# Scatters and gathers that take turns on four semaphores

## The chip, the core and the metric

The kernel runs on one core of a Trainium2 chip. Its engines are PE (matrix products), DVE (vector work), ACT (activations), POOL (general work, and here the indirect DMAs) and SP (which issues the plain DMAs). The metric is the time of one execution on the device in microseconds (us). The kernel before takes 384.06 us, the median of three runs that lie between 383.12 and 384.25.

## The reference

The input x holds 2 batches of 2048 tokens of 128 numbers. Each token is normalised, and then goes through an attention and through a mixture of 16 experts, of which each token uses two:

```python
xn = _layernorm(x, axis=-1)
x = x + attn(xn) + ffn(xn)

def attn(x):                      # N = 2048 tokens, D = 128
    s = einsum('bni,oi->bno', x, W_spin) + b_spin
    scores = einsum('bnd,bmd->bnm', einsum('bnd,od->bno', s, W_J), s) / sqrt(D)
    local = einsum('bnm,bmd->bnd', softmax(scores), s)
    return tanh(beta * (s + einsum('bmd,od->bmo', mean(s), W_global) + local))

def ffn(x):
    logits = x @ Wg.T + bg
    top_vals, top_idx = top_k(logits, 2)
    cw = softmax(top_vals) placed at top_idx
    gu = x @ Wgu + bgu            # per expert
    gate, up = min(gu[..., ::2], 7), clip(gu[..., 1::2], -7, 7)
    out_e = ((up + 1) * gate * sigmoid(1.702 * gate)) @ Wd + bd
    return sum over experts of cw * out_e
```

## The kernel before

The 4096 tokens lie as 32 tiles of 128 rows (NT = 32). The attention runs in 8 chunks of 512 queries, each over 16 tiles of keys: 128 steps of scores, exponentials and weighted sums, written out by hand for PE, ACT and DVE. After step 80 (MOE_AT) the attention is interrupted for the experts, and its last 48 steps follow them.

While the attention runs, DVE and POOL work out which two experts each token wants and which row ("slot") of a table in HBM it gets for each. The tokens are then sorted by copying: POOL issues, for the first choice (c = 0) and for the second (c = 1), 32 scatters each. One scatter writes the 128 rows of a tile, 64 KB, to the slots that `posu` names in `slots_x` (line 457). Between the two batches POOL fetches a list for the biases, does some subtractions for the attention, and writes the second choice's weights into the tokens (line 454); for this it waits until the whole first batch has landed. SP waits for both batches (lines 317 and 318) and then loads the slots in 20 groups of 512, from which PE, ACT, DVE and POOL compute the experts' results. SP stores these to `slots_y`.

When all results are stored (lines 477 and 478), POOL gathers them back: for each of 8 output chunks (k) four gathers into `made` for the first choice and four into `gy` for the second, each of 128 rows and 128 KB, 64 gathers in all (line 487). They start while the last part of the attention runs. For a chunk from the third on, the first gather into `gy` waits until DVE has emptied this buffer (`both_added`); from the fifth on, the first gather into `made` waits until the chunk four before has been stored (`stored`). These are ten gathers with a wait. The other 54, but for the first of all, wait for nothing. For each chunk DVE adds the two halves (`add_both`, line 1166), the parts of the result (`add_parts`, `finish`) and the attention field, and SP stores it. For the last chunk the additions stand at the end of DVE's program in pieces, so that only the last two gathers are needed at the very end.

How the DMAs are counted: each adds 16 to a semaphore when it has landed. All 32 scatters of a batch share one (`scat[c]`, waited for at 512). The gathers of a chunk share one (`gat[k]`, at 128); those of the last chunk have three: `gat_last` for `made`, `gat_half[0]` and `gat_half[1]` for two gathers into `gy` each.

Each engine runs its own list of instructions in order. POOL has only indirect DMAs on its queue; SP's DMAs have a queue of their own.

Of the kernel before, what the change touches and what calls it, by code (L numbers as in the profile page):

```python
# [20 lines left out]
def build(nc, x, W_spin, b_spin, W_global, W_J, beta, Wg, bg, Wgu, bgu, Wd, bd, out):  # L21
    NB, N, D = x.shape
    NE, _, F2 = Wgu.shape
# [3 lines left out]
    NT = NB * TB  # L27
    CB = TB // 4
    NCH = NT // 4
    NSB = NCH  # L30
# [7 lines left out]
    LAG = 2  # L38
    RING = 4
    MOE_AT = 5 * TB  # L40

# [12 lines left out]
    with ExitStack() as ctx:  # L56
# [10 lines left out]
        def sem(name):  # L67
            return ctx.enter_context(nc.semaphore(name))

        xn = sb("xn", [P, NT, D])  # L70
# [105 lines left out]
        eid_kept, cols_in, wb_clear = sem("eid_kept"), sem("cols_in"), sem("wb_clear")  # L176
        dlt, exp_dlt = sem("dlt"), sem("exp_dlt")
        oh_ready, routed, eid_ready, route_done = sem("oh_ready"), sem("routed"), sem("eid_ready"), sem("route_done")
        scat = [sem("scat0"), sem("scat1")]
        weights_in, w_kept, ones_in = sem("weights_in"), sem("w_kept"), sem("ones_in")  # L180
        route_dve, route_pool = sem("route_dve"), sem("route_pool")
        xg_in = [sem("xg_in0"), sem("xg_in1")]
# [2 lines left out]
        gu_done, y_done = sem("gu_done"), sem("y_done")  # L185
        gate_ready, up_ready, ga_ready = sem("gate_ready"), sem("up_ready"), sem("ga_ready")
        th_ready, au_ready, y_ready = sem("th_ready"), sem("au_ready"), sem("y_ready")
        gat = [sem(f"gat{k}") for k in range(NSB - 1)]
        gat_last, gat_half = sem("gat_last"), [sem("gat_half0"), sem("gat_half1")]
        x_added, both_added, parts_added, fin_ready = sem("x_added"), sem("both_added"), sem("parts_added"), sem("fin_ready")  # L190
        stored = [sem(f"stored{k}") for k in range(NSB)]

# [44 lines left out]

        def gated_fill(g):
            return g + NG if isinstance(g, int) and g >= NG - 2 else 2 * g + 3

        def bc(ap, shape, at):
            return ap.unsqueeze(at).broadcast_to(shape)
# [7 lines left out]
        def _(sp):  # L250
            with nc.allow_non_contiguous_dma(reason="small vectors"):
# [63 lines left out]
                bias_in(1, 1)  # L315
                tokens_in(4)
                for c in range(2):
                    sp.wait_ge(scat[c], 16 * NT)
                sp.wait_ge(s_fill, s_no["X", CB * TB - 1] + 1)
                for u in range(2):  # L320
                    sp.dma_start(xy[:, u], slots_x_v[:, 4 * u:4 * u + 4]).then_inc(xg_in[u], 16)
# [26 lines left out]
                for k in range(NSB):  # L348
                    if k == 4:
                        tokens_in(7)  # L350
                    for h in range(2 if k == NSB - 1 else 1):
                        t = 4 * (k % CB) + 2 * h
                        n = 2 if k == NSB - 1 else 4
# [7 lines left out]
        def _(pool):  # L361
# [76 lines left out]
            for c in range(2):  # L438
                if c:
                    pool.wait_ge(eid_ready, 1)  # L440
                    pool.wait_ge(bd_kept, 16)
                    pool.indirect_dma_start(b_rows[:].rearrange("t s n -> t (s n)").bitcast(F32), None, b_d,
                                            bass.IndirectOffsetOnAxis(ap=eid_u[0:NSLOT_TILES], axis=0)).then_inc(b_found, 16)
                    pool.wait_ge(route_done, 1)
                    for k in range(CB, NCH):
                        t = 4 * (k - CB)
                        pool.wait_ge(row_h[1], k - CB + 1)
                        g.tensor_tensor(rows[1][:, 1, t:t + 4, 1:D], xn[:, TB + t:TB + t + 4, 1:D],  # L448
                                        rows[1][:, 0, t:t + 4, 1:D].bitcast(F32), ALU.subtract)
                    g.memset(rows[1][:, 0, :, 0:1].bitcast(F32), 1.0)  # L450
                    g.memset(rows[1][:, 1, :, 0:1].bitcast(F32), 0.0).then_inc(row_l[1], 1)
                    pool.wait_ge(scat[0], 16 * NT)
                pool.wait_ge(routed, c + 1)
                g.tensor_copy(xn[:, :, 0], w12[:, c]).then_inc(weights_in, 1)
                pool.wait_ge(weights_in, c + 1)
                for t in range(NT):
                    pool.indirect_dma_start(slots_x, bass.IndirectOffsetOnAxis(ap=posu[:, c, t:t + 1], axis=0),  # L457
                                            xn[:, t], None).then_inc(scat[c], 16)

            def weights_out(n):  # L460

# [18 lines left out]
            for k in range(NSB):  # L480
                for c in range(2):
                    if c and k >= 2:
                        pool.wait_ge(both_added, k - 1)
                    if c == 0 and k >= 4:
                        pool.wait_ge(stored[k - 4], 16)
                    for t in range(4):
                        pool.indirect_dma_start((made[:, k % 4], gy[:, k % 2])[c][:, t], None, slots_y,  # L487
                                                bass.IndirectOffsetOnAxis(ap=posu[:, c, 4 * k + t:4 * k + t + 1], axis=0)
                                                ).then_inc(gat[k] if k < 7 else (gat_last, gat_half[t // 2])[c], 16)

        @block.tensor
        def _(pe):
# [113 lines left out]
            def score(i):  # L606
                k, j = divmod(i, TB)
                b = k // CB
                o = s_bank("X", i)
                if MOE_AT <= i < MOE_AT + 2:  # L610
                    pe.wait_ge(up_ready, NG if s_no["X", i] % 3 == 2 else NG - 1)
# [353 lines left out]
        def _(dve):  # L965
# [196 lines left out]
                v.tensor_tensor(f, f, xs[:, k % 2], ALU.add).then_inc(x_added, 1)  # L1162

            def add_both(k):
                dve.wait_ge(gat[k], 128)
                v.tensor_tensor(made[:, k % 4], made[:, k % 4], gy[:, k % 2], ALU.add).then_inc(both_added, 1)

            def add_parts(k):
# [97 lines left out]
            combine(7, 0)  # L1266
            combine(7, 1)

            dve.wait_ge(gat_last, 64)
            dve.wait_ge(ld_x[7], 32)  # L1270
            m = made[:, 3]
            link(v.tensor_tensor(m[:, :, 0:D], m[:, :, 0:D], m[:, :, D:2 * D], ALU.add))
# [2 lines left out]
            link(v.tensor_tensor(m[:, :, 0:D], m[:, :, 0:D], field[:, NT - 4:NT], ALU.add))  # L1275
            for h in range(2):
                t = slice(2 * h, 2 * h + 2)
                dve.wait_ge(gat_half[h], 32)
                link(v.tensor_tensor(m[:, t, 0:D], m[:, t, 0:D], gy[:, 1, t, 0:D], ALU.add))
                v.tensor_tensor(m[:, t, 0:D], m[:, t, 0:D], gy[:, 1, t, D:2 * D], ALU.add).then_inc(fin_ready, 1)  # L1280

# [22 lines left out]
```

## Time and profile before

| what | us |
|---|---|
| median of three runs | 384.06 |
| lowest, highest | 383.12, 384.25 |
| the profiled execution | 383.24 |
| its span in the profile | 381.4 |
| PE busy | 334.2 (88%) |
| DVE busy | 301.6 (79%) |
| ACT busy | 259.0 (68%) |
| POOL busy | 215.5 (56%) |
| DMA queue of POOL's indirect DMAs | 11.6% of 16 engines' span |
| DMA queue of SP's DMAs | 27.7% of 16 engines' span |

The span runs from the first instruction that the profile shows to the last; the execution's own time is 1.84 us longer. Busy time of POOL for an indirect DMA is the time in which POOL works out the addresses; the transfer itself comes behind it and is given as time "to landing". Idle time of an engine is put down to what ended it: a semaphore of another engine or of a DMA, or "issue", when nothing that the profile shows was waited for.

### The profile page before, as it was taken

Reading aid. Unit: us, or ns where it says so; the run is one execution under the profiler, and the core shown is the slowest. Engines: PE = TensorE matmul, PEld = TensorE weight load, DVE = VectorE, ACT = ScalarE, POOL = GpSimd, SP = SyncE. Lnnn points to the kernel's source line nnn. Section 1 sums busy time; section 2 is a strip of 40 time slices with the busy share of each in tenths; the row PEclk is TensorE's granted clock in tenths of the full one; section 3 lists DMA queues with packets and bytes.
Section 4 is the critical chain, followed back from the end, with each engine's and each line's share of the span. In section 5 each row is a group of like instructions: output and inputs, shape, how many; then the busy total and the mean of one; then the engine's idle time right before and its main releaser. Section 6 shows DMA issues by size and latency. Waiting matters only on the chain.

```text
span 381.4 us, 5955 instructions
## 1 busy us (share of the span) xinstructions
PE 334.2 (88%) x1773; PEld 276.6 (73%) x1774; DVE 301.6 (79%) x599; ACT 259.0 (68%) x517; POOL 215.5 (56%) x247
## 2 busy tenths in 40 slices
PE   2769799897999999999997998999979999998950
PEld 1647588665688788888876988888958787786730
DVE  4896776999978968879856778787858989976873
ACT  4945866664589687687753878777787686597730
POOL 5608795122677788777614334334215777777771
PEclk9996999999999999999998999999999999999985
DMA  5999400000011210312130657666354354456541
GB/s 142 326 334 407 169 0 2 0 3 27 21 49 57 76 56 24 92 48 79 48 112 30 190 183 211 191 204 206 121 169 134 111 151 124 122 131 150 135 127 57
DMA packets 41414, 45.92 MB, mean 120 GB/s; under 512 B 3828, under 2 KB 33140, under 8 KB 41388
## 3 DMA queue, kind: packets, MB, share of 16 engines
q1 hardware_dynamic: 36220, 32.94, 27.7%
q0 software_dynamic: 5168, 12.67, 11.6%
q8 instruction: 12, 0.20, 0.2%
q14 instruction: 14, 0.11, 0.1%
HBM read 23.46 MB, written 22.12 MB: 120 GB/s over the span
## 4 chain that ended last, share of the span: by engine, by line
POOL 35%; PE 27%; DVE 14%; issue 13%; DMA 4%; ACT 3%; SPq 1%; POOLq 0%; ACTq 0%; DVEq 0%
POOL slots_x L457 16%; POOL made L487 8%; POOL gy L487 8%; PE PS L496 6%; PE PS L497 5%; PE PS L498 5%; DVE mx L1009 4%; DVE pl L994 2%; DVE pl L1156 2%; PE PS L719 2%; PE PS L603 2%; PE PS L706 2%; PE PS L550 2%; POOL rows L448 1%; PE PS L721 1%
## 5 line engine op out<-in xcount | busy, mean ns | idle before, releaser
L994 DVE TENSOR_TENSOR pl<-PS,ph 128x512 fp32r<-128x512 f32 x128 | 87.6, 685 | 27.9 <-ACT ph L861 27.2
L852 ACT ACTIVATE PS<-PS 128x512 f32<-128x512 f32 x128 | 74.8, 584 | 49.5 <-PE PS L498 47.7
L1009 DVE TENSOR_REDUCE mx<-PS 128x1 f32<-128x512 f32 x128 | 84.3, 681 | 10.1 <-PE PS L550 10.0
L861 ACT ACTIVATE ph<-PS 128x512 fp32r<-128x512 f32 x128 | 76.5, 598 | 12.1 <-PE PS L498 0.4
L457 POOL DMA_INDIRECT slots_x<-xn,posu x64 | 62.3, 974 | 19.8 <-issue 18.9
L550 PE MATMUL PS<-xT,gq 128*128 128x512 f32 x128 | 48.7, 419 | 7.8 <-DVE mx L1009 7.5
L496 PE MATMUL PS<-ph,rows 128*128 128x512 f32 x128 | 51.6, 403 | 3.2 <-DVE pl L994 3.1
L496 PE MATMUL PS<-gq,xT 128*128 128x512 f32 x128 | 52.6, 411 | 1.3 <-DVE pl L994 1.3
L498 PE MATMUL PS<-gq,xT 128*128 128x512 f32 x128 | 50.1, 391 | 0.0
L498 PE MATMUL PS<-ph,rows 128*128 128x512 f32 x128 | 50.1, 391 | 0.0
L497 PE MATMUL PS<-pl,rows 128*128 128x512 f32 x128 | 50.0, 391 | 0.0
L497 PE MATMUL PS<-gq,xT 128*128 128x512 f32 x128 | 50.0, 390 | 0.0
L487 POOL DMA_INDIRECT made<-slots_y,posu x32 | 31.4, 980 | 20.1 <-DMA slots_y<-yr 10.7
L476 POOL TENSOR_TENSOR gu_sb<-gu_sb 128x512 f32<-128x512 f32 x20 | 25.6, 1280 | 28.5 <-DVE gu_sb L1233 28.5
L487 POOL DMA_INDIRECT gy<-slots_y,posu x32 | 33.6, 1051 | 9.8 <-issue 9.8
L550 PEld LDWEIGHTS PS<-xT,gq 128*128 128x128 f32 x128 | 24.2, 192 | 18.0 <-DVE mx L1009 13.9
L496 PEld LDWEIGHTS PS<-ph,rows 128*128 128x128 f32 x128 | 24.0, 188 | 10.9 <-DVE pl L994 6.7
L937 ACT ACTIVATE yr<-PS,w_slot 128x256 f32<-128x256 f32 x80 | 31.4, 487 | 0.0
L496 PE MATMUL PS<-w,ph 128*128 x80 | 24.9, 312 | 5.4 <-DVE pl L1156 4.0
L496 PEld LDWEIGHTS PS<-gq,xT 128*128 128x128 f32 x128 | 24.1, 189 | 6.3 <-DVE pl L994 2.2
L498 PEld LDWEIGHTS PS<-gq,xT 128*128 128x128 f32 x128 | 24.0, 188 | 5.3
L498 PEld LDWEIGHTS PS<-ph,rows 128*128 128x128 f32 x128 | 24.0, 188 | 5.2
(188 smaller groups left out, 690.1 us busy)
## 6 DMA issues: line engine op xcount, KB each, us to landing
slots_y<-yr SPq DMA_DIRECT2D x20, 512.0 KB, 3.1
slots_x<-xs SPq DMA_DIRECT2D x1, 5120.0 KB, 22.5
xy<-slots_x SPq DMA_DIRECT2D x20, 256.0 KB, 2.9
xn<-in_L_attn_x SPq DMA_DIRECT2D x8, 256.0 KB, 5.2
w_f<-in_L_ffn_Wgu SPq DMA_DIRECT2D x1, 2048.0 KB, 11.3
late<-in_L_ffn_Wgu SPq DMA_DIRECT2D x1, 2048.0 KB, 16.9
xs<-in_L_attn_x SPq DMA_DIRECT2D x8, 256.0 KB, 3.3
out_y<-made SPq DMA_DIRECT2D x7, 256.0 KB, 3.0
```

What stands on the lines that cost most here:

```text
L457: pool.indirect_dma_start(slots_x, bass.IndirectOffsetOnAxis(ap=posu[:, c, t:t + 1], axis=0), xn[:, t], None).then_inc(scat[c], 16)
L476: g.tensor_tensor(gu_sb[:, u, 1], gu_sb[:, u, 1], gu_sb[:, u, 0], ALU.mult).then_inc(au_ready, 1)
L487: pool.indirect_dma_start((made[:, k % 4], gy[:, k % 2])[c][:, t], None, slots_y, bass.IndirectOffsetOnAxis(ap=posu[:, c, 4 * k + t:4 * k ...
L496: mm(o, ah, bh, start=start, stop=False)
L497: mm(o, ah, bl, start=False, stop=False)
L498: return mm(o, al, bh, start=False, stop=stop)
L550: mm(o, gq[:, k % 3, 0, a * P:(a + 1) * P], xT[k // CB][:, 0, 512 * c:512 * c + 512], start=True, stop=True).then_inc(mx_fill, 1)
L852: A(S[:, n % 3], S[:, n % 3], ACT.Exp).then_inc(exp_done, 1)
L861: A(ph[:, i % RING], S[:, n % 3], ACT.Copy).then_inc(s_hi, 1)
L937: ins = A(yr[:, u, 2 * h + a], O[:, h, 2 * D * a:2 * D * a + 2 * D], ACT.Copy, scale=w_slot[:, g, 2 * h + a:2 * h + a + 1])
L994: v.tensor_tensor(dst, S[:, n % 3], high.bitcast(F32), ALU.subtract).then_inc(s_lo, 1)
L1009: v.tensor_reduce(mx4[:, a, c:c + 1], MX[:, n % 2], AX.X, ALU.max).then_inc(mx_free, 1)
```

## The change

The 32 scatters of a batch take turns on four semaphores instead of sharing one, and so do the 64 gathers through all chunks. Before scatter t (t from 4 on) POOL waits until scatter t - 4 has landed; before gather n (n from 4 on), until gather n - 4 has. The number of semaphores stays the same: eight for the scatters instead of two, four for the gathers instead of ten. Whoever waited for a number of these DMAs on one semaphore now waits for the same DMAs on four. No instruction moves to another place, and no transfer changes.

```diff
+    UNDER_WAY = 4
...
-        scat = [sem("scat0"), sem("scat1")]
+        scat = [[sem(f"scat{c}_{w}") for w in range(UNDER_WAY)] for c in range(2)]
...
-        gat = [sem(f"gat{k}") for k in range(NSB - 1)]
-        gat_last, gat_half = sem("gat_last"), [sem("gat_half0"), sem("gat_half1")]
+        gat = [sem(f"gat{w}") for w in range(UNDER_WAY)]
...
+        def gathered(n, w):
+
+            return 16 * ((n - w + UNDER_WAY - 1) // UNDER_WAY)
...
                 for c in range(2):
-                    sp.wait_ge(scat[c], 16 * NT)
+                    for w in range(UNDER_WAY):
+                        sp.wait_ge(scat[c][w], 16 * NT // UNDER_WAY)
...
-                    pool.wait_ge(scat[0], 16 * NT)
+                    for w in range(UNDER_WAY):
+                        pool.wait_ge(scat[0][w], 16 * NT // UNDER_WAY)
...
                 for t in range(NT):
+                    if t >= UNDER_WAY:
+                        pool.wait_ge(scat[c][t % UNDER_WAY], 16 * (t // UNDER_WAY))
                     pool.indirect_dma_start(slots_x, bass.IndirectOffsetOnAxis(ap=posu[:, c, t:t + 1], axis=0),
-                                            xn[:, t], None).then_inc(scat[c], 16)
+                                            xn[:, t], None).then_inc(scat[c][t % UNDER_WAY], 16)
...
                     for t in range(4):
+                        n = 8 * k + 4 * c + t
+                        if n >= UNDER_WAY:
+                            pool.wait_ge(gat[n % UNDER_WAY], 16 * (n // UNDER_WAY))
                         pool.indirect_dma_start((made[:, k % 4], gy[:, k % 2])[c][:, t], None, slots_y,
                                                 bass.IndirectOffsetOnAxis(ap=posu[:, c, 4 * k + t:4 * k + t + 1], axis=0)
-                                                ).then_inc(gat[k] if k < 7 else (gat_last, gat_half[t // 2])[c], 16)
+                                                ).then_inc(gat[n % UNDER_WAY], 16)
...
             def add_both(k):
-                dve.wait_ge(gat[k], 128)
+                for w in range(UNDER_WAY):
+                    dve.wait_ge(gat[w], gathered(8 * k + 8, w))
...
-            dve.wait_ge(gat_last, 64)
+            for w in range(UNDER_WAY):
+                dve.wait_ge(gat[w], gathered(8 * NSB - 4, w))
...
-                dve.wait_ge(gat_half[h], 32)
+                for w in range(UNDER_WAY):
+                    dve.wait_ge(gat[w], gathered(8 * NSB - 2 + 2 * h, w))
```

POOL's list at the start of the second batch of scatters. Before (`xn` are the tokens, `w` the weights, `slots_x` the table of slots, `posu` the slot numbers; "waits" names the semaphores, and x31 stands for 31 equal instructions):

```order
L450 MEMSET rows 128x16
L451 MEMSET rows 128x16
L454 COPY xn<-w 128x32 [waits routed,scat0]
L457 DMA slots_x<-xn,posu 10240x128 [waits weights_in]
L457 DMA slots_x<-xn,posu 10240x128 x31
L464 COPY w_slot<-xy 128x4 [waits xg_in0]
```

After:

```order
L455 MEMSET rows 128x16
L456 MEMSET rows 128x16
L460 COPY xn<-w 128x32 [waits scat0_3,scat0_2,routed,scat0_1,scat0_0]
L465 DMA slots_x<-xn,posu 10240x128 [waits weights_in]
L465 DMA slots_x<-xn,posu 10240x128 x3
L465 DMA slots_x<-xn,posu 10240x128 [waits scat1_0]
L465 DMA slots_x<-xn,posu 10240x128 [waits scat1_1]
L465 DMA slots_x<-xn,posu 10240x128 [waits scat1_2]
```

The copy waits on four semaphores for the first batch instead of one, and from the fifth scatter on each scatter has a wait of its own; the pattern goes on to the end of the batch.

POOL's list at the gathers of the fourth output chunk and the first of the fifth (`slots_y` are the experts' results). Before:

```order
L487 DMA made<-slots_y,posu 128x256 x4
L487 DMA gy<-slots_y,posu 128x256 [waits both_added]
L487 DMA gy<-slots_y,posu 128x256 x3
L487 DMA made<-slots_y,posu 128x256 [waits stored0]
L487 DMA made<-slots_y,posu 128x256 x3
```

After:

```order
L498 DMA made<-slots_y,posu 128x256 [waits gat0]
L498 DMA made<-slots_y,posu 128x256 [waits gat1]
L498 DMA made<-slots_y,posu 128x256 [waits gat2]
L498 DMA made<-slots_y,posu 128x256 [waits gat3]
L498 DMA gy<-slots_y,posu 128x256 [waits gat0,both_added]
L498 DMA gy<-slots_y,posu 128x256 [waits gat1]
L498 DMA gy<-slots_y,posu 128x256 [waits gat2]
L498 DMA gy<-slots_y,posu 128x256 [waits gat3]
L498 DMA made<-slots_y,posu 128x256 [waits gat0,stored0]
L498 DMA made<-slots_y,posu 128x256 [waits gat1]
```

Each gather has a wait on one of the four semaphores in turn, and the two that had a wait before keep it beside the new one.

## Rows read from the trace of the kernel before

**Rows 1.** The page: span, and chain that ended last by engine and line
```profile
span 381.4 us, 5955 instructions
...
POOL 35%; PE 27%; DVE 14%; issue 13%; DMA 4%; ACT 3%; SPq 1%; POOLq 0%; ACTq 0%; DVEq 0%
POOL slots_x L457 16%; POOL made L487 8%; POOL gy L487 8%; PE PS L496 6%; PE PS L497 5%; PE PS L498 5%; DVE mx L1009 4%; DVE pl L994 2%; DVE pl L1156 2%; PE PS L719 2%; PE PS L603 2%; PE PS L706 2%; PE PS L550 2%; POOL rows L448 1%; PE PS L721 1%
```

**Rows 2.** The chain at the scatters' end: start us, us, what
```profile
187.53 2.23 DMA slots_x<-xn,posu
...
189.81 2.76 DMA xy<-slots_x
```

**Rows 3.** PE's waits between 180 and 200 us: us, times, longest
```profile
PE PS L603 <- POOL xy L466: 0.7, 1, 0.7
```

**Rows 4.** The chain at the start of the gathers
```profile
288.20 0.79 issue
288.99 1.03 POOL made L487
```

**Rows 5.** DVE in order of time: start us, us, instruction, idle before
```profile
335.32 1.22 DVE L1166 TENSOR_TENSOR made<-made,gy 128x1024 f32<-128x1024 f32 x1
...
365.51 1.22 DVE L1166 TENSOR_TENSOR made<-made,gy 128x1024 f32<-128x1024 f32 x1 [0.66 <-DMA gy<-slots_y,posu]
...
375.44 0.42 DVE L1279 TENSOR_TENSOR made<-made,gy 128x256 f32<-128x256 f32 x1 [1.43 <-DMA gy<-slots_y,posu]
```

**Rows 6.** Instructions by line: busy us, mean ns of one | idle before
```profile
L457 POOL DMA_INDIRECT slots_x<-xn,posu x64 | 62.3, 974 | 19.8 <-issue 18.9 <-POOL xn L454 0.9
...
L487 POOL DMA_INDIRECT gy<-slots_y,posu x32 | 33.6, 1051 | 9.8 <-issue 9.8
L487 POOL DMA_INDIRECT made<-slots_y,posu x32 | 31.4, 980 | 20.1 <-DMA slots_y<-yr 10.7 <-issue 9.4
```

**Rows 7.** Line 457 alone: the scatters' us from issue to landing
```profile
DMA to landing us min/median/max: 2.2/2.2/3.8
```

**Rows 8.** Line 487 alone: ns of a gather into gy, and landings
```profile
L487 POOL DMA_INDIRECT gy<-slots_y,posu x32: 942/947/1812, 294.1 to 371.8; - x32
...
DMA to landing us min/median/max: 2.7/2.9/5.6
```

**Rows 9.** DMA issues at 308.67, 319.10, 340.16, 360.58: count, us to landing
```profile
gy<-slots_y,posu POOLq DMA_INDIRECT x1, 4.5
...
gy<-slots_y,posu POOLq DMA_INDIRECT x1, 4.4
...
xs<-in_L_attn_x SPq DMA_DIRECT2D x1, 256.0 KB, 5.8
gy<-slots_y,posu POOLq DMA_INDIRECT x1, 5.6
...
gy<-slots_y,posu POOLq DMA_INDIRECT x1, 4.9
```

**Rows 10.** POOL in order of time, the first scatter of each batch
```profile
100.45 1.21 POOL L457 DMA_INDIRECT slots_x<-xn,posu  x1 [0.62 <-POOL xn L454]
...
147.61 1.03 POOL L457 DMA_INDIRECT slots_x<-xn,posu  x1 [0.28 <-POOL xn L454]
```

**Rows 11.** POOL in order of time, gathers of L487
```profile
314.92 0.94 POOL L487 DMA_INDIRECT gy<-slots_y,posu  x1 [0.30 <-issue]
...
335.54 1.81 POOL L487 DMA_INDIRECT gy<-slots_y,posu  x1 [0.31 <-issue]
...
345.17 0.95 POOL L487 DMA_INDIRECT made<-slots_y,posu  x1 [0.30 <-issue]
...
365.59 1.97 POOL L487 DMA_INDIRECT made<-slots_y,posu  x1 [0.30 <-issue]
...
371.81 1.39 POOL L487 DMA_INDIRECT gy<-slots_y,posu  x1 [0.30 <-issue]
```

**Rows 12.** Line 56 alone: POOL's closing DRAIN, ns and start us
```profile
L56 POOLq DRAIN  x1: 24633/24633/24633, 356.6 to 356.6; - x1
```

## The prediction

> **What bounds the kernel now.** I read the chain that ended last first. POOL holds 35% of the 381.4 us span, more than PE's 27%, and nearly all of it is indirect DMAs: the scatters of L457 with 16%, the gathers of L487 with 8% and 8% [rows 1]. Then I looked at the two joints where such a stage meets the rest.
>
> At the first joint the last scatter is issued at 187.53 and lands 2.23 us later, and SP loads the first slots at 189.81 [rows 2]. PE, which then turns them, stands still for only 0.7 us there [rows 3]. So a scatter stage that ends later delays the expert stage by as much, and one that ends earlier gains 0.7 us at most. At the second joint POOL waits for the expert results, and its first gather starts 0.79 us after they are there [rows 4]. Of the end, DVE's list shows the last addition at 375.44 after 1.43 us of idling for the last gather [rows 5]: a later gather stage costs its full delay, and an earlier one gains 1.4 us at most, since the attention work is then what ends last.
>
> So all 128 DMAs lie on the path, and a cost that each of them paid would be multiplied. The question is what a wait on the DMA four places ahead costs.
>
> **The waits on the scatters.** 28 of each batch of 32 get one, 56 in all. A scatter takes 0.974 us of POOL, and 18.9 us of idling, over the 62 that do not open a batch, is 0.30 us before each [rows 6]: one every 1.28 us, so that the one four places ahead was issued 5.1 us earlier. Scatters land after 2.2 us in the median and 3.8 at most [rows 7]. The semaphore is there 1.3 us early at worst, 2.9 us typically. Cost: nothing. The landings that the trace gives are the second batch's alone; for the first, the nearest row is the second's, and the other end is the longest landing of any gather, 5.6 us, with the slowest hand-over, 0.79 us [rows 4]: 5.6 + 0.79 - 5.1 = 1.3 us, once. I take 0, for the same bytes go to the same tensor at the same pace.
>
> **The waits on the gathers.** 60 of 64 get one. Their usual duration is 0.947 us [rows 8], the gap 9.8 us over 32, again 0.30 to 0.31 us [rows 6]: 1.25 us each, 4.99 us for four. The median landing of 2.9 us leaves 2.1 us of margin, but the longest is 5.6 us [rows 8], so here the wait can bind. Read gather by gather, the four longest are 4.5, 4.4, 5.6 and 4.9 us [rows 9]. What it costs depends on how soon after the landing a waiting DMA starts. The nearest rows: 0.30 us between any two DMAs, 0.28 us from a copy's end at the start of the second scatter batch, 0.62 us at the first [rows 10], 0.79 us after the wait for the expert results [rows 4]. I take 0.30, what also stands in front of a DMA that waits for nothing, because POOL has just worked in this case and comes from no long idling.
>
> Gather issued at 340.16: lands at 345.76, start at 346.06 instead of 345.17, 0.89 us late. Gather issued at 360.58: lands at 365.48, start at 365.78 instead of 365.59, 0.19 us late [rows 9, 11]. The other two stay inside 4.99 us (4.5 + 0.30, 4.4 + 0.30). Sum 1.1 us. With 0.79 in place of 0.30 the four give 1.38, 0.68, 0.30 and 0.20 us, 2.6 us. With a start at the landing itself it is 0.6 us, from the first alone. Below that: nothing binds, 0.
>
> The Trainium skill's page "DMA: Bandwidth & Descriptors", section "Anatomy of one DMA — SWDGE (gpsimd) path", puts a DMA at about 2.0 us plus its bytes over 436 GB/s; by this a gather's 128 KB make an estimated 2.3 us, never near 4.99, and the sum would be 0. The 2.9 us median fits about as well as one can ask, the 5.6 us does not, so I keep the row.
>
> **What hides the waits that don't bind.** POOL's sequencer reaches its closing DRAIN at 356.6 [rows 12], while the last gather starts at 371.81 [rows 11]: at 1.25 us each it is twelve DMAs ahead. Ten gathers already carry a wait (for DVE's sums or the stores), and their gap is 0.30 us like all others, as at 314.92 [rows 11]. After the change this lead shrinks to the margin, 2.1 us for a median gather and 2.9 us for a scatter. That is more than the slowest hand-over seen, 0.79 us, so POOL should still always find its next DMA ready. If it does not, see the second rival. Queued behind a waiting gather are only later gathers; DVE's additions wait for those, so a stalled gather reaches DVE as later data. The sum of chunk 6 already waits for its data at 365.51 [rows 5]; the attention work has the 1.4 us of cover at the end.
>
> **The other edits.** DVE waits on four counts where it waited on one, SP on eight for two, POOL's second copy on four for one. The extra ones belong to DMAs that landed before the one that each of them waited for anyhow; the engine passes them while it stands there. If none were hidden and each cost what the shortest release shows, 0.28 us [rows 10], the three extra ones of the last addition would come to 0.8 us; fewer waits nowhere gain anything. I take 0.
>
> **Sum.** The profiled execution took 383.24 us, 1.84 more than its span. With 1.1 us that gives 384.3. The median of the runs is 384.06, 0.8 above the profiled one, and this is what will be compared: 384.06 + 1.1 = 385.1 us, from 384.7 (0.6) to 386.7 (2.6) inside this case.
>
> **Rivals.**
> *The bound never binds.* Usually 2.9 / 1.25, between two and three gathers, are under way, so four is no limit, and the change does nothing. The 5.6 us came beside a token load of 256 KB [rows 9]; in most executions it may fall elsewhere, and the two stalls vanish. Against it: the loads and stores that stretch landings are in every execution. 384.1 us.
>
> *The lead is needed.* A DMA that waits to be released may not start as one out of a full queue does. The first ones after a wait took 1.21, 1.03 and 1.03 us [rows 4, 10] where their kind takes 0.97 and 0.95: at least 0.06 us more. Paid by all 116 waiting DMAs that is 7 us, 391 us; with 0.25 us each, as the first of all, 29 us. It decides as soon as the time from release to start exceeds the margin of 2.1 us, or the extra is paid whether or not the DMA was late. For it: the twelve DMAs of lead go away. Against it: the ten waits of today cost nothing, but they are all long satisfied when POOL comes to them, so they do not exclude it.
>
> *The gathers shift against DVE.* 64 gathers took 32 x (0.980 + 1.051) = 65.0 us where 64 x 0.947 would be 60.6: 4.4 us went into single long ones [rows 6, 8]. The long ones stand beside DVE's additions in SBUF: 1.81 us at 335.54 beside the sum at 335.32, 1.97 us at 365.59 beside the one at 365.51 [rows 5, 11]. A stall moves the gathers against these sums and can avoid some of it or meet more. It can gain at most the 1.4 us of cover at the end: 382.6 us. The Trainium skill's page "SBUF — State Buffer", section "SBUF: two separate sides", says that a DVE operation in a two-port mode locks POOL out from writing descriptors; the trace agrees as far as these two pairs go. Nothing in the change aims the shift, so it goes either way by chance.
>
> **How the numbers follow.** Two to four bound waits: 0.52. Nothing binds: 0.22. The lead is needed: 0.13. A lucky shift: 0.08. The remaining 0.05 I leave to slower things that the rows do not show. A measurement of this kernel can tell about 0.3%, 1.15 us, from no change. The likeliest case lies across this line, at +0.6 to +2.6 us around +1.1: I count 0.27 of its 0.52 as within and 0.25 as slower. With nothing binding all but 0.01 is within. The lead gives slower, the shift faster but for 0.01. Faster 0.07, within 0.49, slower 0.44. The range leaves out the upper part of the lead's case (0.11) and the best of the shifts (0.05): 383.0 to 389.0 us; the likeliest case's own is 384.7 to 386.7.
>
> **What will show it.** Right: POOL's gaps before scatters stay at 0.30 us; before the gathers one to four gaps grow, to at most some 1.7 us, each ended by the landing of the gather four places ahead, and the worst follows the token load near 340 us; the DRAIN comes within some 5 us before the last gather instead of 15; scatter durations stay at 0.97. The step on hand-over is wrong if a gap ended by a landing is far from 0.3 us after it. The lead rival shows as all gaps above 0.30 or all durations above 0.97. The forecast fails if either is so, or if the gathers' total of 65.0 us changes by more than the stalls.

## The result

The changed kernel takes 389.61 us (median of ten runs, 387.75 to 392.24). The kernel before, timed beside it, takes 384.37 us (ten runs, 382.85 to 385.4). The ratio is 1.0144, with a 95% interval from 1.0115 to 1.0173: 5.2 us slower, outside the range of 383.0 to 389.0, and 4.5 us over the forecast of 385.1.

The profiled execution took 389.01 us, its span is 387.3, which is 5.9 us longer than before. The page shows the same 45.92 MB of transfers and nearly the same busy times (POOL 215.3 us for 215.5, PE 334.0 for 334.2). The time went into waiting, as the span and the chain by engine and line show [rows 1]:

```profile
span 387.3 us, 5987 instructions
...
POOL 30%; PE 27%; issue 14%; DVE 14%; DMA 10%; ACT 3%; SPq 1%; POOLq 0%; DVEq 0%; ACTq 0%
POOL slots_x L465 15%; POOL made L498 7%; POOL gy L498 6%; PE PS L507 6%; PE PS L508 5%; PE PS L509 5%; DVE mx L1020 4%; DMA gy<-slots_y,posu 4%; DMA slots_x<-xn,posu 3%; DVE pl L1167 2%; PE PS L614 2%; PE PS L730 2%; DVE pl L1005 2%; PE PS L717 2%; PE PS L561 2%
```

The DMA landings' share in the chain went from 4% to 10%, with scatters' and gathers' landings as lines of their own. POOL's list in order of time (start us, us busy, instruction, in brackets the idle time before it and what ended it) shows where, first for the scatters, to be read beside [rows 10]:

```profile
99.83 1.21 POOL L465 DMA_INDIRECT slots_x<-xn,posu  x1 [0.62 <-POOL xn L460]
...
107.66 0.95 POOL L465 DMA_INDIRECT slots_x<-xn,posu  x1 [0.30 <-issue]
...
111.44 0.96 POOL L465 DMA_INDIRECT slots_x<-xn,posu  x1 [0.30 <-issue]
117.20 0.96 POOL L465 DMA_INDIRECT slots_x<-xn,posu  x1 [4.79 <-DMA slots_x<-xn,posu]
...
151.93 1.03 POOL L465 DMA_INDIRECT slots_x<-xn,posu  x1 [0.28 <-POOL xn L460]
...
191.42 0.96 POOL L465 DMA_INDIRECT slots_x<-xn,posu  x1 [0.31 <-issue]
```

Where a batch's first scatter waits for POOL's own work on `xn` there are 0.62 and 0.28 us; all other gaps but one are 0.30 or 0.31 us. The eleventh scatter stood for 4.79 us until the seventh, issued at 107.66, had landed. By the chain that ended last it landed at 116.93, and the eleventh started 0.27 us after that. The batches' ends follow: the second batch starts at 151.93 instead of 147.61, the last scatter at 191.42 instead of 187.53 [rows 2, 10]. The gathers, beside [rows 4, 11]:

```profile
292.38 1.03 POOL L498 DMA_INDIRECT made<-slots_y,posu  x1 [10.69 <-DMA slots_y<-yr]
...
349.79 0.94 POOL L498 DMA_INDIRECT made<-slots_y,posu  x1 [1.59 <-DMA gy<-slots_y,posu]
...
358.87 0.95 POOL L498 DMA_INDIRECT made<-slots_y,posu  x1 [0.51 <-issue]
...
369.76 0.94 POOL L498 DMA_INDIRECT made<-slots_y,posu  x1 [0.96 <-DMA gy<-slots_y,posu]
...
377.86 0.95 POOL L498 DMA_INDIRECT gy<-slots_y,posu  x1 [0.30 <-issue]
```

Three gaps have grown, to 1.59, 0.51 and 0.96 us: 2.16 us more than three times 0.30. The first and the last are each ended by the landing of the gather four places ahead. The one of 0.51 us is put down to "issue": the gather four places ahead had landed at 358.07, 0.80 us before the start. The same gather has such a gap, of 0.39 to 0.60 us, in four of the kernels below, and no run shows why. The first gather is 3.4 us later than before, the last one 6.05 us, and the span 5.9. So a good half of the loss in this execution comes with the scatters, and the rest with the gathers. The groups by line (busy us, mean ns of one, idle time before and what ended it) say that the instructions themselves cost what they did [rows 6]:

```profile
L465 POOL DMA_INDIRECT slots_x<-xn,posu x64 | 62.0, 968 | 24.3 <-issue 18.6 <-DMA slots_x<-xn,posu 4.8 <-POOL xn L460 0.9
...
L498 POOL DMA_INDIRECT made<-slots_y,posu x32 | 33.5, 1047 | 22.3 <-DMA slots_y<-yr 10.7 <-issue 8.7 <-DMA gy<-slots_y,posu 2.6
L498 POOL DMA_INDIRECT gy<-slots_y,posu x32 | 31.6, 987 | 9.7 <-issue 9.7
```

The scatters' mean is 0.968 us for 0.974; the gathers' 65.1 us are before's 65.0. The landings, asked for one at a time (count, us from issue to landing), are what was not foreseen for the scatters. The first row is a plain DMA of SP, then come the scatters issued at 107.66 and 108.92, then the gathers issued at 343.51 and 364.11 [rows 9]:

```profile
eid_d<-eid SPq DMA_DIRECT2D x1, 0.3 KB, 6.7
...
slots_x<-xn,posu POOLq DMA_INDIRECT x1, 9.3
...
slots_x<-xn,posu POOLq DMA_INDIRECT x1, 8.2
...
gy<-slots_y,posu POOLq DMA_INDIRECT x1, 6.0
...
gy<-slots_y,posu POOLq DMA_INDIRECT x1, 5.4
```

Two scatters issued 1.26 us apart land at 116.9 and 117.1, and the next, issued at 110.18, lands 7.1 us later at 117.3: something held them and then let go. Beside them runs a tiny DMA, `eid_d<-eid`, 320 bytes that take 6.7 us. It writes the list of experts' columns, one 4-byte number from each of 80 partitions, side by side into HBM. SP's list shows it, and the two DMAs that read the list back once it has landed:

```profile
107.21 0.33 SPq L301 DMA_DIRECT2D eid_d<-eid  x1
113.92 1.60 SPq L305 DMA_DIRECT2D cols_of<-eid_d  x2
```

The same row stood in the trace of the kernel before, in its list of DMA issues, and the prediction did not read it:

```profile
eid_d<-eid SPq DMA_DIRECT2D x1, 0.3 KB, 6.4
```

What PE makes of the late scatters stands in its list of waits between 185 and 205 us, against [rows 3]:

```profile
PE PS L614 <- POOL xy L474: 5.1, 1, 5.1
```

The 0.7 us have become 5.1. And POOL's sequencer reaches its DRAIN at 377.0, 0.9 us before the last gather starts, where it was 15 us ahead [rows 12]:

```profile
L57 POOLq DRAIN  x1: 10070/10070/10070, 377.0 to 377.0; - x1
```

### The profile page after: what moved, and what is told of

Read it like the earlier page. It is cut to its first block, busy times and chain, and to the rows that moved or that the text cites. A ratio compares the mean times of both kernels' runs of the same rounds, so it can differ in the third digit from the quotient of the medians.

```text
span 387.3 us, 5987 instructions
## 1 busy us (share of the span) xinstructions
PE 334.0 (86%) x1773; PEld 276.4 (71%) x1774; DVE 301.9 (78%) x599; ACT 259.3 (67%) x517; POOL 215.3 (56%) x247
## 2 busy tenths in 40 slices
DMA packets 41414, 45.92 MB, mean 119 GB/s; under 512 B 3828, under 2 KB 33140, under 8 KB 41388
## 4 chain that ended last, share of the span: by engine, by line
POOL 30%; PE 27%; issue 14%; DVE 14%; DMA 10%; ACT 3%; SPq 1%; POOLq 0%; DVEq 0%; ACTq 0%
POOL slots_x L465 15%; POOL made L498 7%; POOL gy L498 6%; PE PS L507 6%; PE PS L508 5%; PE PS L509 5%; DVE mx L1020 4%; DMA gy<-slots_y,posu 4%; DMA slots_x<-xn,posu 3%; DVE pl L1167 2%; PE PS L614 2%; PE PS L730 2%; DVE pl L1005 2%; PE PS L717 2%; PE PS L561 2%
## 5 line engine op out<-in xcount | busy, mean ns | idle before, releaser
L1005 DVE TENSOR_TENSOR pl<-PS,ph 128x512 fp32r<-128x512 f32 x128 | 87.5, 685 | 28.4 <-ACT ph L872 27.7
L872 ACT ACTIVATE ph<-PS 128x512 fp32r<-128x512 f32 x128 | 76.5, 598 | 12.1 <-PE PS L509 0.4
L498 POOL DMA_INDIRECT made<-slots_y,posu x32 | 33.5, 1047 | 22.3 <-DMA slots_y<-yr 10.7
L498 POOL DMA_INDIRECT gy<-slots_y,posu x32 | 31.6, 987 | 9.7 <-issue 9.7
L507 PEld LDWEIGHTS PS<-ph,rows 128*128 128x128 f32 x128 | 24.2, 189 | 11.7 <-DVE pl L1005 7.6
L1167 DVE TENSOR_TENSOR pl<-PS,ph 128x512 fp32r<-128x512 f32 x40 | 25.7, 680 | 6.4 <-ACT ph L887 6.2
L507 PEld LDWEIGHTS PS<-gq,xT 128*128 128x128 f32 x128 | 24.3, 190 | 6.2 <-DVE pl L1005 2.2
L887 ACT ACTIVATE ph<-PS 128x512 fp32r<-128x512 f32 x20 | 12.0, 598 | 24.1 <-PE PS L614 24.1
```

The costliest lines, as they stand in the source:

```text
L507: mm(o, ah, bh, start=start, stop=False)
L872: A(ph[:, i % RING], S[:, n % 3], ACT.Copy).then_inc(s_hi, 1)
L1005: v.tensor_tensor(dst, S[:, n % 3], high.bitcast(F32), ALU.subtract).then_inc(s_lo, 1)
L1167: v.tensor_tensor(pair[1], tiles4(T[:, bank]), pair[0].bitcast(F32), ALU.subtract).then_inc(t_lo, 1)
```

## The experiments

Each kernel was timed beside runs of the kernel before. Its ratio is to these, with its 95% interval. Two kernels were run only once, and there the traces decide, not the times.

**One half of the change at a time.** The theory after the result: a wait costs only where a DMA lands later than four places take ("landing theory"). The rival is the prediction's second: each waiting DMA starts a little later ("lead theory").

```diff
 # scatters only: the gathers' part taken back
-        gat = [sem(f"gat{w}") for w in range(UNDER_WAY)]
+        gat = [sem(f"gat{k}") for k in range(NSB - 1)]
...
-                        if n >= UNDER_WAY:
-                            pool.wait_ge(gat[n % UNDER_WAY], 16 * (n // UNDER_WAY))
```

> Only the scatters take turns on four semaphores; the gathers wait and count as in the kernel before. Landing theory (a wait costs only where a DMA takes longer to land than four places last): one gap of some 4.8 us at the eleventh scatter of the first batch, every other gap 0.30 us, the first gather some 3.4 to 4.5 us later than before's 289.0, and the whole 3.5 to 4.5 us above before. Lead theory (each DMA that waits starts a little later): 56 of the 116 waits, so about half of the 5.2 us, 2.5 us, in gaps or durations that are all a little longer, and no single large gap.

Measured: ratio 1.0148 (1.0103 to 1.0193), 389.27 us against 383.86. In POOL's order of time:

```profile
111.92 0.95 POOL L466 DMA_INDIRECT slots_x<-xn,posu  x1 [0.52 <-DMA slots_x<-xn,posu]
117.58 0.96 POOL L466 DMA_INDIRECT slots_x<-xn,posu  x1 [4.70 <-DMA slots_x<-xn,posu]
...
296.65 1.03 POOL L496 DMA_INDIRECT made<-slots_y,posu  x1 [10.73 <-DMA slots_y<-yr]
```

One gap of 4.70 us and a small one of 0.52 before it, nothing else: the landing theory's picture. But the whole is 5.4 us slower, where 3.5 to 4.5 were expected. The first gather is 7.7 us later than before's 288.99, not 3.4 to 4.5. The last scatter started at 192.3, and from there to the first gather this run took 104.3 us, the kernel before 101.5 and the changed one 101.0. In this stretch the granted clock was 0.93 here, 0.98 before and 0.97 in the changed kernel; so the excess of this profile goes with a lower clock of PE, of which more below.

```diff
 # gathers only: the scatters' part taken back
-                    if t >= UNDER_WAY:
-                        pool.wait_ge(scat[c][t % UNDER_WAY], 16 * (t // UNDER_WAY))
```

> Only the gathers take turns; the scatters are as in the kernel before. Landing theory: two to four gaps over 0.30 us among the gathers, 1 to 2.5 us together, and 1 to 2.5 us above before; the scatter stage ends as in before. Lead theory: 60 of 116 waits, about 2.7 us, spread over all gathers. The two theories differ in where the time lies, less in its sum.

Measured: ratio 1.0069 (1.0039 to 1.0100), 385.65 us against 383.86.

```profile
313.77 1.90 POOL L494 DMA_INDIRECT made<-slots_y,posu  x1 [0.45 <-DMA gy<-slots_y,posu]
...
346.00 0.94 POOL L494 DMA_INDIRECT made<-slots_y,posu  x1 [1.16 <-DMA gy<-slots_y,posu]
...
355.21 0.95 POOL L494 DMA_INDIRECT made<-slots_y,posu  x1 [0.56 <-issue]
```

The waits that grew are these three: 0.15, 0.86 and 0.26 us above 0.30, 1.3 us together. The scatters are as before. The medians differ by 1.8 us, inside the 1 to 2.5 expected (the ratio's interval is wider, 1.5 to 3.8 us), and the time lies in a few gaps, not in all. So the scatters' half is the larger one, 5.4 us of difference alone beside 1.8. The two make 7.2 us and not 5.2. The lower ends of their intervals add up to 1.4%, inside the whole's 1.15 to 1.73%, so that chance may be all of it.

**A bound that never binds, and one that binds always.**

```diff
-    UNDER_WAY = 4
+    UNDER_WAY = 8
```

> The changed kernel with turns on eight semaphores instead of four, each waiting for the DMA eight places ahead (24 scatters of each batch and 56 gathers wait). Landing theory: eight places last 10.1 us for scatters and 10.0 us for gathers, more than the longest landings of 9.3 and 6.0 us, so no gap over 0.30 us and the time of the kernel before, within 0.3%: 383.3 to 385.5. Lead theory: nearly as many waits (104 against 116), so nearly as slow, 388 to 389.5.

Measured: ratio 1.0019 (0.9996 to 1.0043), 384.26 us against 383.86, no difference that could be told. The scatters' landings:

```profile
DMA to landing us min/median/max: 2.2/2.2/8.8
```

The long landing of 8.8 us is there as ever, and no gap over 0.31 us answers it, as eight places last ten. 104 DMAs still carry a wait here, each for a landing that has come by then. The lead theory falls.

```diff
-    UNDER_WAY = 4
+    UNDER_WAY = 2
```

> The changed kernel with turns on two semaphores, each DMA waiting for the one two places ahead. Landing theory with a hand-over of 0.28 us: a gather starts 2.9 + 0.28 = 3.2 us after the one two places ahead instead of 2.5, that is 0.34 us more for each of 62, 21 us; a scatter 2.2 + 0.28 = 2.48 us after it instead of 2.54, so nothing, but for the one that waits out the long landing near 107 us, some 7 us. Sum 26 to 30 us: 410 to 414. Lead theory (a DMA that finds the queue empty costs at least 0.06 us and up to 0.25 more in itself): durations of scatters rise above 0.97 us, and the scatter batches take 2 to 8 us longer beside that gap.

Measured: ratio 1.1121 (1.1070 to 1.1172), 426.4 us against 383.26: slower as said, but by 43 us where 26 to 30 stood. By line:

```profile
L465 POOL DMA_INDIRECT slots_x<-xn,posu x64 | 61.9, 967 | 32.4 <-DMA slots_x<-xn,posu 28.7 <-issue 2.7 <-POOL xn L460 0.9
...
L498 POOL DMA_INDIRECT made<-slots_y,posu x32 | 35.0, 1094 | 29.1 <-DMA slots_y<-yr 10.7 <-DMA gy<-slots_y,posu 8.6 <-DMA made<-slots_y,posu 7.1
...
L498 POOL DMA_INDIRECT gy<-slots_y,posu x32 | 31.2, 976 | 29.5 <-DMA made<-slots_y,posu 15.3 <-DMA gy<-slots_y,posu 12.3 <-issue 1.8
```

POOL's own durations stay (scatters 0.967 us for 0.974), so a DMA that finds the queue empty costs nothing in itself that shows. The idle time in front of the gathers, without the 10.7 us for the expert results, is 47.9 us where it was 19.2 [rows 6]: 0.46 us for each of 62, not 0.34. The scatters lost more than the one stall: their idle time rose from 19.8 to 32.4 us, 12.6, where 7 were expected, from several landings between 2.5 and 4 us. Together the idle times grew by 41.3 of the 43 us. The expectation for the gathers left out two things. The median landing was put in where the long ones count too: the mean landing here is 3.1 us. And not every gather starts 0.28 us after a landing, as the chain that ended last shows (start us, us, what):

```profile
349.80 4.78 DMA gy<-slots_y,posu
354.58 0.26 issue
354.84 2.81 DMA gy<-slots_y,posu
357.65 0.02 issue
357.68 0.02 POOLq L497
357.69 0.72 issue
```

The gather at 354.84 starts 0.26 us after the landing that it waits for, the next one in the chain, at 358.42, 0.77 us after. The second is one of the ten gathers with a second wait (for `both_added` or `stored`). POOL's sequencer, which steps through POOL's list, spends an instruction of its own on it, the POOLq of line 497; there are ten of these. Reckoned for every gather that was held up, these ten start 0.71 to 0.81 us after the landing, and the others 0.21 to 0.31 us, but for one (the second of the seventh chunk, 0.83 us).

**What holds the scatters.** Three things happen at 107 to 117 us: the 80 small writes, their reading back, and two fetches of instructions. First the write in another form:

```diff
-    eid_d = nc.dram_tensor("eid_d", [NSLOT_TILES, 1], I32, kind="Internal").ap()
+    eid_d = nc.dram_tensor("eid_d", [NSLOT_TILES, P], I32, kind="Internal").ap()
...
-        eid = sb("eid", [P, 1], I32)
+        eid_row = sb("eid_row", [P, P], I32)
+        eid = eid_row[:, 0:1]
...
-                sp.dma_start(eid_d, eid[0:NSLOT_TILES]).then_inc(eid_kept, 16)
+                sp.dma_start(eid_d, eid_row[0:NSLOT_TILES]).then_inc(eid_kept, 16)
...
-                    sp.dma_start(cols_of[:, 2 * at:NG + 2 * at, 4 * at:4 * at + 4], four).then_inc(cols_in, 16)
+                    for a in range(4):
+                        sp.dma_start(cols_of[:, 2 * at:NG + 2 * at, 4 * at + a:4 * at + a + 1],
+                                     four[:, a, :, 0:1]).then_inc(cols_in, 16)
```

> The changed kernel, but the list of experts' columns goes to HBM as 80 rows of 512 bytes (the value and 127 zeros) instead of 80 rows of 4 bytes, and is read back in 8 small DMAs instead of 2. Small-write theory (the 80 writes of 4 bytes hold up everything that writes to HBM for some 9 us, and so the scatters under way): the landings near 107 us fall from 9.3 to about 2.2 us, the gap of 4.8 us goes, and 4 us or so of the 5.2 us come back: 385 to 386. Rival, read-back or instruction fetches (the reads that follow, or the 16 KB and 8 KB fetches of instructions at 112 to 117 us, hold the DMA engines): the landings stay at 7 us or more, and the time stays near 389.6.

Measured: ratio 1.0046 (1.0019 to 1.0073), 384.93 us against 383.86. The write's row among the DMA issues (size, us to landing):

```profile
eid_d<-eid_row SPq DMA_DIRECT2D x1, 40.0 KB, 1.7
```

And the scatters' landings:

```profile
DMA to landing us min/median/max: 2.2/2.2/4.2
```

128 times the bytes land in 1.7 us instead of 6.7. No scatter takes over 4.2 us, the gap of 4.79 us is gone, and 1.1 us of the loss is left; in the trace three gaps before gathers come to 1.2 us above 0.30 each. This edit also changed how the list is read back, so the reading was moved alone:

```diff
                 sp.wait_ge(eid_kept, 16)
+                for w in range(UNDER_WAY):
+                    sp.wait_ge(scat[0][w], 16 * NT // UNDER_WAY)
```

> The changed kernel; SP reads the list of experts' columns back only when the first batch of scatters has landed. The 80 writes of 4 bytes stay where they are, at 107 us. Small-write theory: the landings near 107 us stay at 8 to 10 us, the gap at the eleventh scatter stays at 4 to 5 us, the time near 389.6. Rival, the read-back holds up the scatters from 114 to 117 us: the landings end with the write at about 114, the gap falls to some 1.7 us, and the time to some 386.5.

Measured: ratio 1.0202 (1.0145 to 1.0259), 390.7 us against 383.26. The write was issued at 108.17, the reading at 146.34. POOL in order of time:

```profile
112.40 0.96 POOL L467 DMA_INDIRECT slots_x<-xn,posu  x1 [0.30 <-issue]
117.27 0.96 POOL L467 DMA_INDIRECT slots_x<-xn,posu  x1 [3.92 <-DMA slots_x<-xn,posu]
```

The landing of the scatter issued at 108.61:

```profile
slots_x<-xn,posu POOLq DMA_INDIRECT x1, 8.4
```

It lands at 117.0, 8.8 us after the write's issue, with no reading anywhere near. So it is not the reading that holds the scatters to this point. In the changed kernel the same scatter landed 9.7 us after the write's issue, and write and scatters stand in the same order and distance in both; in the other kernels with the write and the reading in place it is 9.2 to 9.8 us. Whether the reading adds the last 0.4 to 1.0 us is not shown. The time is 1.1 us above the 389.6 expected; its interval reaches down to the changed kernel's ratio. Then the write itself was moved:

```diff
                 sp.wait_ge(eid_ready, 1)
+                for w in range(UNDER_WAY):
+                    sp.wait_ge(scat[0][w], 16 * NT // UNDER_WAY)
                 sp.dma_start(eid_d, eid[0:NSLOT_TILES]).then_inc(eid_kept, 16)
```

> The changed kernel; SP writes the 80 values of 4 bytes, and reads them back, only when the first batch of scatters has landed, at about 142 us, in POOL's pause of 6 us between the batches. Small-write theory: the first batch has no gap over 0.30 us; the write holds HBM until about 152, so that the first scatters of the second batch land late (up to 5 us) but inside their four places; a gap of at most 1 us there; the time 385 to 386.5, as with the wide write. Rival (the gap comes from something else at 107 to 117 us, as the instruction fetches): the gap of 4 to 5 us stays at the eleventh scatter, and the time near 389.6.

Measured: ratio 1.0056 (1.0034 to 1.0077), 385.41 us against 383.26. The write was issued at 141.53 and took 5.9 us. The scatters' landings:

```profile
DMA to landing us min/median/max: 2.2/2.2/4.4
```

The first batch has no gap over 0.31 us, though the two fetches of instructions still come between 112 and 118 us. The gap goes when the write goes, and so it is not the fetches. The second batch's first five scatters take 3.0 to 4.4 us, inside their four places; but with the wide write too one at 151.05, beside a load of tokens, takes 4.2 us, so how much of this is the write's is not shown. What about the write is it, that its pieces are small or that they lie side by side? Two kernels were run once each, the first an edit of the one with the wide write:

```diff
-                sp.dma_start(eid_d, eid_row[0:NSLOT_TILES]).then_inc(eid_kept, 16)
+                sp.dma_start(eid_d[:, 0:1], eid_row[0:NSLOT_TILES, 0:1]).then_inc(eid_kept, 16)
```

> As the kernel with the wide write, but of each row only the 4 bytes of the value are written, 512 bytes apart in HBM, instead of 80 values side by side; one look. If 80 writes side by side are what holds HBM up (they fall on the same 320 bytes): the write lands in 2 to 3 us, no landing of a scatter near 107 us over 4 us, no gap. If it is their size of 4 bytes wherever they go: the write lands in 6 to 7 us, the scatters' landings are 8 to 10 us, the gap 4 to 5 us as in the changed kernel.

Measured: 385.8 us in one run. The write among the DMA issues:

```profile
eid_d<-eid_row SPq DMA_DIRECT2D x1, 0.3 KB, 1.6
```

The same 80 pieces of 4 bytes, 512 bytes apart, land in 1.6 us, the longest landing of a scatter is 3.9 us, and no scatter has a gap. So the small size alone does not hold anything up; the place has to do with it. One rival stands: the table in HBM is also 128 times as large in these kernels and may lie elsewhere, and no run left the pieces side by side in the larger table.

```diff
-                sp.dma_start(eid_d[:, 0:1], eid_row[0:NSLOT_TILES, 0:1]).then_inc(eid_kept, 16)
+                sp.dma_start(eid_d[:, 0:16], eid_row[0:NSLOT_TILES, 0:16]).then_inc(eid_kept, 16)
```

> As the kernel before this one with 64 bytes of each row written instead of 4, 512 bytes apart; one look. If the place decides, as the one before: fast. If the size decides, and 512 bytes were enough while 4 are not: an answer on which side 64 bytes fall, a landing of the write near 1.7 or near 6.7 us, and a gap of none or 4 to 5 us with it.

Measured: 383.66 us in one run; the write lands in 1.6 us, the longest scatter in 4.2. It agrees with the one before and adds nothing to it.

**What stretches the gathers.**

```diff
-                    if k == 4:
+                    if k == 6:
                         tokens_in(7)
```

> The changed kernel; the last load of tokens (256 KB, chunk 7) is issued before the store of chunk 6 instead of chunk 4. Contention theory for the gathers' gaps: the gap of 1.3 us near 348 us goes or falls below 0.5 us, since the gather that landed after 6.0 us was issued beside this load; a new one of at most 1 us may show where the load is now, after 360 us. The scatters' gap of 4.8 us stays, so the whole gains at most 1.3 us: 388.3 to 389.6. Rival (the long landing belongs to the store of an output chunk or to the gather's rows): the gap stays, no gain.

Measured: ratio 1.0204 (1.0172 to 1.0237), 390.42 us against 383.26. SP issued the token load at 363.51 instead of 343.43, and the gap near 349 us is gone. The only one that is left among the gathers:

```profile
369.95 0.94 POOL L498 DMA_INDIRECT made<-slots_y,posu  x1 [1.69 <-DMA gy<-slots_y,posu]
```

It is 1.39 us above 0.30, more than the 1 us allowed for. It stands before the same gather that already had a gap of 0.96 us in the changed kernel; the gather that it waits for now lands after 6.1 us beside the load, where it took 5.4 without it. So the first gap goes where the load goes, and adds to the one that is there; what makes that one was not tested. The gaps together are 0.8 us smaller, but no time came back: 390.42 us, where 388.3 to 389.6 were expected.

**A faster kernel?** The wide write was put into the kernel before, with the rest of that edit as above:

```diff
-                sp.dma_start(eid_d, eid[0:NSLOT_TILES]).then_inc(eid_kept, 16)
+                sp.dma_start(eid_d, eid_row[0:NSLOT_TILES]).then_inc(eid_kept, 16)
```

> The kernel before with the wide write (80 rows of 512 bytes, read back in 8 DMAs). Nothing in the kernel before waits for a single scatter of the first batch, so the held-up landings should cost it nothing: the time of before within 0.3%, 383 to 385. Rival (the held-up HBM costs before something too, through instruction fetches or the batch's end): 1 us or more faster.

Measured: ratio 1.0009 (0.9986 to 1.0031), 384.65 us against 383.71. Held-up landings cost nothing that shows where nobody waits for them one by one. No kernel here beats the kernel before.

## Why the prediction was wrong

- **The waits on the scatters: wrong, and this is the step that failed.** It bounded the unseen landings of the first batch by the gathers' 5.6 us with 0.79 us of hand-over, 1.3 us, and took 0. The batch's landings reached 9.3 us, and the wait cost 4.5 us over the usual gap. The landing alone was more than the whole bound allowed for. The argument, that the same bytes go to the same tensor at the same pace, left out what else writes to HBM at that time. The trace of before had it: 320 bytes of SP that took 6.4 us.
- **The waits on the gathers: the mechanism right, the size short.** Forecast 1.1 us from two gathers, those behind the long landings of 5.6 and 4.9 us. Measured 2.16 us in three gaps. The two largest, 1.29 and 0.66 us above 0.30, stand within two gathers of where they were said to (behind the landing beside the token load, and behind one of the seventh chunk), with landings of 6.0 and 5.4 us instead of 5.6 and 4.9. The third, 0.21 us, was not foreseen, and its cause is open. Alone, the gathers' half cost 1.8 us.
- **The hand-over: the size right, the reason not.** 0.30 us was taken. The chain of the changed kernel has 0.27 us from the landing to the eleventh scatter, and 0.26 us behind each of the two longest gather landings. But the 0.79 us of the expert results was put down to long idling. With two places, gathers that stood for only 0.8 us show 0.7 to 0.8 us as well, when they have a second wait. The chain of the kernel before has such a wait instruction in front of its first gather too (POOLq L478 at 288.18). The two long stalls of the changed kernel fell on gathers with one wait, so 0.30 us fitted; nothing in the prediction had ruled out the others.
- **The lead: its rival falls.** POOL's sequencer went from 15 us ahead to 0.9 us, and, apart from the third gap, neither durations nor gaps grew elsewhere. With eight places nothing grew at all, and with two places the scatters' durations stayed.
- **The joints: right for the path, nearly for the size.** The last scatter came 3.9 us later, PE waited 4.4 us more, and the first gather came 3.4 us later. That a late scatter stage is paid in full held, near enough, in this execution; in others the clock adds to it (below).
- **The other edits at nothing:** with eight places all of them are still there, and the ratio of 1.0019 (0.9996 to 1.0043) leaves 1.7 us for them at most.
- **The shift against DVE:** not seen. The gathers took 65.1 us for 65.0.

The page "DMA: Bandwidth & Descriptors" of the Trainium skill (section "Queues, rings and completion order") says that a semaphore's increment lands only after every earlier write of the same DMA engine, over all its queues. The trace agrees in this much: a scatter's landing is its semaphore's, and three scatters under way with the small write were released within 0.4 us, at 116.9 to 117.3. By this rule alone they would be free when the write has landed, at 113.9 in the changed kernel; they were held 3 us longer. Why is open. The same page (section "Specifications") warns of transfers under 512 bytes, for which the DMA engine reads, changes and writes back. Here 80 pieces of 4 bytes cost nothing to be seen when they lay 512 bytes apart (1.6 us), and 6.7 us side by side; it is the second that one has to look for. That pieces side by side wait for each other is a guess from this, not shown.

## What to carry to other kernels

A wait on a single DMA makes its worst landing count, where a wait on a batch lets it pass unseen. So before one bounds how many are under way, one reads the longest landing of each batch, and where the trace gives none, looks for whatever else goes to the same memory then, a small transfer that takes long above all. If anything waits beside small pieces that several partitions write to HBM, try laying them apart or widening them; here either took the scatters' gap away.

## What the runs showed of the hardware

A POOL DMA that waits for another's landing starts 0.2 to 0.3 us after it, about the 0.30 us that stand in front of one that waits for nothing; with a second wait in front of it, 0.7 to 0.8 us after it, even where the second wait was satisfied long before (with two places the first chunk's sum ran at 317.0, and the gather that needs it started at 336.16, 0.8 us after the landing it waited for). What was not expected is PE's clock. The table by stretches of the changed kernel (length, then busy us of PE, its weight loads, DVE, ACT and POOL with their instructions, then the granted clock, DMA share and GB/s) shows it after PE's wait of 5.1 us:

```profile
190.00:193.00 3.00, 2.15 (x10) 1.41 (x8) 1.67 (x4) 2.61 (x5) 1.93 (x2) 1.00 0.15 53
193.00:196.00 3.00, 0.00 (x0) 0.00 (x0) 0.52 (x1) 0.00 (x0) 0.00 (x0) 0.74 0.32 97
196.00:199.00 3.00, 1.74 (x7) 1.58 (x8) 0.00 (x0) 0.56 (x1) 0.58 (x4) 0.50 0.30 90
```

PE does nothing from 193 to 196, the clock falls, and from 196 to 199 it is 0.50, the lower of the two levels, when PE works again. Of the kernels in which PE waited only 0.7 us there, the kernel before had 0.79 from 202 to 210, the one with the gathers' half 0.57, and the ones with eight places and the wide write 1.00. So the late scatters are not its only cause.

What goes with it shows between kernels. From the last scatter to the first gather 100.0 to 100.1 us passed in the three with eight places, the wide write and the late write, where the mean clock was 1.00; 101.5 us in the kernel before at 0.98; and 104.3 to 104.4 us at 0.93 in the ones with the scatters' half and the late reading. Of the changed kernel's ten executions, the two with the highest mean clock (0.971 and 0.972) took 387.75 and 388.75 us, the two with the lowest (0.956 and 0.960) 392.24 and 391.85. So a lower clock goes with up to some 4 us. How much of this the late scatters bring on, and with it the clock's share in the loss, is open.
